# A four-layer vision tower on eight cores: split and reordered steps of its first stages, and attention scores over 32 partitions

### What does this kernel compute?

```python
loc = dwconv(gelu(conv(x, pl_w, pl_b, stride=16)), pl_dw, pl_pw, pl_pwb)     # "pl"
g = gelu(dwconv(gelu(conv(wavelet_packet(x), pg_w1, pg_b1)), pg_dw, pg_pw, pg_pwb))  # "pg"
glob = conv(g, pg_w2, pg_b2)                                                  # "w2"
h = (1 - gate) * loc + gate * glob
h = relu(dwconv(h, f1...)); h = relu(dwconv(h, f2...)); h = dwconv(loc + h, f3...)
t = layernorm(h) * ln_g + ln_b
# layer 0: a recurrence over the tokens (max-stabilised running sums of k and v)
no = maximum(o, u + kt); A = exp(o - no); Bc = exp(u + kt - no); y = (A*p + Bc*vt) / (A*q + Bc)
no2 = maximum(w + o, kt)                   # the running maximum: the scan over k
# layer 1: 8 heads of 24, in thirds q3..q5, k3..k5, v3..v5 of 8 features each
_attn(q4, concat(k3, k4), concat(v3, v4)); _attn(q5, concat(k3, k5), ...); _attn(q5, concat(k4, k5), ...)
# layer 2: 12 heads of 64; layer 3: 12 heads of 16, causal
w = softmax(where(causal, einsum('bhqd,bhkd->bhqk', q, k) * scale, -inf))
```

### Which lines change?

In the tokenizer, the first half of the `w2` product goes ahead of the `pl` product, and one product of zeros goes; ScalarE begins the odd taps of a convolution between the two halves of its input; the two layernorm operations that wait for the late constants move behind the next convolution on ScalarE and on VectorE. In the recurrence, the two halves of k go to two PSUM banks, and each half is evicted and scanned by itself. In the first and third attention, `rows`, the partitions over which the scores contract, is 32 where it was 8 and 16; the added ones hold zeros.

```diff
-            def pointwise(i, conv=None):
+            def pointwise(i, conv=None, parts=(1, 0)):
...
-                for k in (1, 0):
+                for k in parts:
...
-            stay_warm(pe, WARM["tokenizer"][1], 4)
+            pe.wait_ge(S["pw_ev"], 2)
+            pointwise(2, parts=(1,))
             pointwise(1, 1)
-            pe.wait_ge(S["pw_ev"], 2)
-            pointwise(2)
+            pointwise(2, parts=(0,))
...
-            gelu_image(img_b, 4, "pg_b1", 0)
+            gelu_image(img_b, 4, "pg_b1", 0, 0)
             act.wait_ge(S["conv_ev"], 1)
             begin_odd_taps(0)
+            gelu_image(img_b, 4, "pg_b1", 0, 1)
...
             convolved(2, dwo[0][:, 1, :])
-            act.wait_ge(S["consts_loaded"], 16 * 5)
-            act.activation(ln_scale[:, :], row("ln_g"), ACT.Copy, scale=live[:, 0:1])
...
             convolved(3, dwo[1][:, 1, :])
+            act.wait_ge(S["consts_loaded"], 16 * 5)
+            act.activation(ln_scale[:, :], row("ln_g"), ACT.Copy, scale=live[:, 0:1])
...
+            v.wait_ge(S["pw_ev"], 7)
+            conv("f2")
             v.wait_ge(S["consts_loaded"], 16 * 5)
             v.wait_ge(S["zeroed"], 4)
             link(v.scalar_tensor_tensor(ln_shift[:, :], row("ln_b"), live[:, 0:1], clsrow[:, :], ALU.mult, ALU.add))
-            v.wait_ge(S["pw_ev"], 7)
-            conv("f2")
...
-                        m = pe.matmul(ps[0:DH, 2 * i, NT * oh:NT * oh + NT], w_mix[:, s % 2, i, s // 2, oh * DH:oh * DH + DH],
+                        m = pe.matmul(ps[0:DH, 2 * i + (i == 0 and oh), NT * oh:NT * oh + NT],
+                                      w_mix[:, s % 2, i, s // 2, oh * DH:oh * DH + DH],
...
-                m.then_inc(S["kvr_mm"], 1)
+                    if i == 0 or oh == 1:
+                        m.then_inc(S["kvr_mm"], 1)
...
-            act.wait_ge(S["kvr_mm"], 1)
-            act.activation(live_line(kk), k_ps, ACT.Copy).then_inc(S["k_ev"], 1)
             for oh in range(2):
-                ins = act.activation(live_line(kf)[:, oh], k_ps[:, oh], ACT.Identity, bias=col("first", oh))
+                k_ps = chunked(ps[0:DH, oh, 0:2 * NT])[:, oh]
+                act.wait_ge(S["kvr_mm"], oh + 1)
+                act.activation(live_line(kk)[:, oh], k_ps, ACT.Copy).then_inc(S["k_ev"], 1)
+                ins = act.activation(live_line(kf)[:, oh], k_ps, ACT.Identity, bias=col("first", oh))
...
-            v.wait_ge(S["k_ev"], 1)
-            link(v.tensor_tensor_scan(line(omax), line(wst), line(kk), 0.0, ALU.add, ALU.max))
...
             for oh in range(2):
+                v.wait_ge(S["k_ev"], oh + 1)
+                w_half, k_half, o_half = (x[:, oh, :, :].rearrange("p b c -> p (b c)") for x in (wst, kk, omax))
+                link(v.tensor_tensor_scan(o_half, w_half, k_half, 0.0, ALU.add, ALU.max))
...
-        att1 = Attn(2, "a1", 4, 2, 8, 2, 3, 2, 192, 24, 24.0 ** -0.5, (128, 6), 8)
+        att1 = Attn(2, "a1", 4, 2, 32, 2, 3, 2, 192, 24, 24.0 ** -0.5, (128, 6), 8)
...
-        att3 = Attn(6, "a3", 4, 3, 16, 1, 1, 3, 96, 6, 4.0, (DH, 2), 3)
+        att3 = Attn(6, "a3", 4, 3, 32, 1, 1, 3, 96, 6, 4.0, (DH, 2), 3)
```

More of the change, by code:

```diff
@@ L351, in tokenizer_act, with gelu_image @@
             act.wait_ge(S["zeroed"], 2)
[L353 to L357, removed]
+            def gelu_image(img, bank, bias, n, oh):
+                act.wait_ge(S["conv_mm"], n + oh + 1)
+                act.activation(window(img, oh), spread(ps[0:DH, bank + oh, 0:NC]), ACT.Gelu, bias=col(bias, oh))\
+                    .then_inc(S["conv_ev"], 1)
             def convolved(i, dst):
@@ L387, in tokenizer_act @@
             convolved(0, dwo[1][:, 1, :])
-            gelu_image(img_a, 0, "pl_b", 2)
+            gelu_image(img_a, 0, "pl_b", 2, 0)
             act.wait_ge(S["conv_ev"], 3)
             begin_odd_taps(1)
+            gelu_image(img_a, 0, "pl_b", 2, 1)
             for oh in range(2):
@@ L696, in rwkv_act @@
         def rwkv_act(act):
-            k_ps, r_ps = (chunked(ps[0:DH, bank, 0:2 * NT]) for bank in (0, 4))
-            act.wait_ge(S["kvr_mm"], 1)
-            act.activation(live_line(kk), k_ps, ACT.Copy).then_inc(S["k_ev"], 1)
+            r_ps = chunked(ps[0:DH, 4, 0:2 * NT])
             for oh in range(2):
-                ins = act.activation(live_line(kf)[:, oh], k_ps[:, oh], ACT.Identity, bias=col("first", oh))
+                k_ps = chunked(ps[0:DH, oh, 0:2 * NT])[:, oh]
+                act.wait_ge(S["kvr_mm"], oh + 1)
+                act.activation(live_line(kk)[:, oh], k_ps, ACT.Copy).then_inc(S["k_ev"], 1)
+                ins = act.activation(live_line(kf)[:, oh], k_ps, ACT.Identity, bias=col("first", oh))
             ins.then_inc(S["k_ev"], 1)
@@ L705, in rwkv_act @@
                 act.activation(live_line(x), live_line(x), ACT.Exp).then_inc(S["wkv_exp"], 1)
-            act.wait_ge(S["kvr_mm"], 3)
+            act.wait_ge(S["kvr_mm"], 4)
             act_chain.link(act.activation(live_line(er), r_ps, ACT.Exp, scale=-1.0))
@@ L713, in rwkv_dve @@
             link = dve_chain.link
-            k1, v1 = (chunked(ps[0:DH, bank, 0:2 * NT]) for bank in (0, 2))
+            v1 = chunked(ps[0:DH, 2, 0:2 * NT])
             v.wait_ge(S["lines_ready"], 1)
-            v.wait_ge(S["k_ev"], 1)
-            link(v.tensor_tensor_scan(line(omax), line(wst), line(kk), 0.0, ALU.add, ALU.max))
             o0, o1 = omax[:, :, :, 0:T], omax[:, :, :, 1:SL]
             for oh in range(2):
+                v.wait_ge(S["k_ev"], oh + 1)
+                w_half, k_half, o_half = (x[:, oh, :, :].rearrange("p b c -> p (b c)") for x in (wst, kk, omax))
+                link(v.tensor_tensor_scan(o_half, w_half, k_half, 0.0, ALU.add, ALU.max))
                 ins = v.scalar_tensor_tensor(live_line(ea)[:, oh], o0[:, oh], col("decay", oh), o1[:, oh],
@@ L724, in rwkv_dve @@
             v.tensor_tensor(live_line(eb), live_line(kk), o1, ALU.subtract).then_inc(S["wkv_arg"], 1)
-            v.wait_ge(S["k_ev"], 2)
+            v.wait_ge(S["k_ev"], 3)
             link(v.tensor_tensor(live_line(no), live_line(kf), o0, ALU.max))
@@ L728, in rwkv_dve @@
             v.tensor_tensor(live_line(e2), live_line(kf), live_line(no), ALU.subtract).then_inc(S["wkv_arg"], 1)
-            v.wait_ge(S["kvr_mm"], 2)
+            v.wait_ge(S["kvr_mm"], 3)
             v.wait_ge(S["wkv_exp"], 2)
```

### What does the profiler show before the change?

The page is one execution under the profiler, slowest core; times in us unless marked ns, Lnnn a source line. Parts: engine busy times, 40 slices in busy tenths (PEclk is TensorE's granted clock), DMA queues, the critical chain, the costliest instruction groups (busy, mean ns, idle before and its releaser), DMA issues.

```text
span 236.6 us, 4839 instructions; the slowest of 8 cores (232.5 to 236.6 us)
## 1 busy us (share of the span) xinstructions
PE 220.4 (93%) x1972; PEld 170.9 (72%) x1972; DVE 117.9 (50%) x324; ACT 100.0 (42%) x200; POOL 52.6 (22%) x67
## 2 busy tenths in 40 slices
PE   7896999899999999999999999889999899899793
PEld 3794858476768799999585656875967468579683
DVE  1766765823685341131528349695152352554633
ACT  2743326375177340012244359775254305662113
POOL 7888800800000400029494200000000001000000
PEclk9999799999859999999999999999999999999999
DMA  6999999994100285499999084000000000000000
GB/s 154 255 265 284 377 294 338 330 342 140 39 0 3 83 321 136 112 251 245 225 276 278 23 254 195 3 0 0 3 1 0 0 1 3 3 0 0 3 0 13
DMA packets 8933, 31.04 MB, mean 131 GB/s; under 512 B 1184, under 2 KB 2412, under 8 KB 8560
## 3 DMA queue, kind: packets, MB, share of 16 engines
q1 hardware_dynamic: 8768, 30.15, 43.3%
q10 hardware_dynamic: 144, 0.59, 0.8%
HBM read 30.66 MB, written 0.08 MB: 130 GB/s over the span
## 4 chain that ended last, share of the span: by engine, by line
PE 74%; DVE 11%; DMA 6%; SPq 3%; issue 2%; ACT 2%; DVEq 0%; ACTq 0%
PE ps L1210 10%; PE ps L194 8%; PE ps L1257 8%; DMA xt_store<-in_mark 6%; PE ps L1244 5%; PE ps L1476 5%; PE ps L1496 4%; PE ps L867 3%; PE ps L628 2%; PE ps L1465 2%; PE ps L1466 2%; PE ps L908 2%; PE ps L1433 2%; PE ps L857 1%; PE ps L292 1%
## 5 line engine op out<-in xcount | busy, mean ns | idle before, releaser
L194 PE MATMUL ps<-idle 128*128 128x512 bf16 x156 | 42.9, 402 | 1.3 <-POOL idle L1783 1.3
L194 PEld LDWEIGHTS ps<-idle 128*128 128x128 bf16 x156 | 15.6, 103 | 16.4 <-issue 3.4
L189 ACT ACT_TABLE_LOAD x21 | 26.9, 1283 | 1.1 <-PEq L2012 0.7
L1277 ACT ACTIVATE early<-ps 128x408 f32<-128x408 f32 (+2 forms) x18 | 7.6, 423 | 38.3 <-PE ps L1244 30.4
L1210 PE MATMUL ps<-xm,big_w 128*128 128x102 f32 (+1 forms) x192 | 23.4, 271 | 0.0
L1210 PEld LDWEIGHTS ps<-xm,big_w 128*128 128x128 f32 (+1 forms) x192 | 21.6, 182 | 1.1 <-ACT xm L563 0.3
L1336 DVE TENSOR_TENSOR ht<-early,ps 128x408 f32<-128x408 f32 (+2 forms) x18 | 8.5, 471 | 27.4 <-ACT early L1277 19.9
L1257 PE MATMUL ps<-big_w,ht 128*128 128x192 f32 (+1 forms) x96 | 18.4, 331 | 1.3 <-DVE ht L1336 1.3
L1257 PEld LDWEIGHTS ps<-big_w,ht 128*128 128x128 f32 (+1 forms) x96 | 15.3, 190 | 1.6 <-DVE ht L1336 1.5
L1560 POOL TENSOR_TENSOR soft_w_low<-big_w,soft_w_high 97x1536 fp32r<-97x1536 f32 x4 | 13.8, 3440 | 3.5 <-DVE early L1144 3.3
L1809 POOL MEMSET early<- 128x384 f32 x1 | 0.4, 419 | 63.5 <-DVE xn L553 63.5
(11 more groups left out here) (261 smaller groups left out, 425.0 us busy)
## 6 DMA issues: line engine op xcount, KB each, us to landing
big_w<-in_m_up SPq DMA_DIRECT2D x8, 768.0 KB, 18.8
big_w<-in_soft_w SPq DMA_DIRECT2D x8, 576.0 KB
big_w<-in_m_down SPq DMA_DIRECT2D x8, 384.0 KB, 22.0
big_w<-in_m_up SPq DMA_DIRECT2D x8, 288.0 KB, 7.2
attn_w<-in_a_qk SPq DMA_DIRECT2D x1, 1152.0 KB, 6.3
big_w<-in_m_down SPq DMA_DIRECT2D x8, 144.0 KB, 9.6
attn_w<-in_m_shared_up SPq DMA_DIRECT2D x1, 1152.0 KB, 8.2
attn_w<-in_a_qk SPq DMA_DIRECT2D x1, 960.0 KB, 16.3
```

What stands on the lines that cost most here:

```text
L189: act.activation(warm[:, c:c + 1], eps[:, :], fn)
L194: pe.matmul(ps[:, bank, :], idle[:, 0:128], idle, start=True, stop=True)
```

### How long did it take before?

| what | before |
|---|---|
| time, median of 3 runs | 240.67 us (237.51 to 262.35) |
| the profiled execution | 238.43 us, span of its slowest core (core 3) 236.6 us |
| spans of the 8 cores | 232.5 to 236.6 us |
| TensorE busy | 220.4 us, 93% of the span |
| VectorE, ScalarE, GpSimd busy | 117.9, 100.0, 52.6 us |
| products of zeros (`stay_warm`, L194) | 156, 42.9 us |
| chain that ended last | TensorE 74%, VectorE 11%, DMA 6% |

### Faster or slower?

The kernel now needs 0.71% less time.

| | before | after |
|---|---|---|
| time, median of 20 runs | 238.63 us (234.96 to 262.35) | 234.93 us (234.50 to 237.37) |
| ratio of the runs compared | | 0.9929, 95% interval 0.9899 to 0.9958 |
| the profiled execution, its slowest core's span | 238.43 us, 236.6 us (core 3) | 235.34 us, 233.2 us (core 2) |

The changed kernel is a little faster, within 2%: by 0.7% as the runs are compared and by 1.6% of the medians. The ratio takes only runs within 1.5% of the fastest of their kernel; ten of before's 20 lie above that (238.5 us) and none of after's, so it shows less than the medians.

What follows compares the result with a forecast made beforehand. TensorE was taken to set the pace nearly everywhere. Core 3's 236.6 less 1.7, 0.4 and 2.0 gave 232.5, plus 1.8 made 234.3; weighed against 236.3 with the clock drop kept, and load-time spread: 235.3 us, range 233.0 to 239.0.

Steps and rivals of the forecast that it cites:

- The wait for the constants: Tokenizer: ScalarE's layernorm scale waits for late constants, holding the next convolution's eviction; gain about 1.7 us on core 3, 0.5 or nothing elsewhere.
- The split scan of the recurrence: Recurrence: with eviction split, the first half's scan and subtractions run while the second is evicted; 0.4 us on every core.
- The clock behind the scores: First attention: 32 partitions save the clock drop if the clock counts working array; 2.0 us on dropping cores, 6 in 10.
- No cost of the 24 added rows: First attention's scores: matmul time goes by columns, so 32 partitions cost nothing in themselves.
- The reordered products and activations of the tokenizer: Tokenizer: the pointwise reorder saves TensorE 0.4 us, but ScalarE's evictions end at the same moment, so counted as nothing.
- The way to the other side: Clock drop stays and constants, awaited by a TensorE product after the third convolution, still hold one core: 240 us, no change.
- The sum: Core 3: 236.6 less 1.7, 0.4 and 2.0 is 232.5 us; other cores come out alike.
- its two cases: First attention's clock drop gone, 234.3 us, or kept, 236.3 us; the drop's going was given 6 in 10.
- The measure of before: Whole kernel: before's median, 240.67 us, lies above its profiled execution, so over 2% faster is possible, chance 0.36.

### Why the prediction held, and which of its terms missed

The main cause of the measured outcome is that two losses which only some cores had, and which made the slowest core, are gone: the tokenizer's wait for late constants, with the low clock that followed it, and the low clock behind the 8-row scores. On core 3, the slowest before, they were 2.64 and 1.66 us of the 4.0 us that its span fell. Each was taken out and put back by itself, and the stages answer on the cores that had the loss: with 32 partitions in the scores as the only change, no core took over 13.49 us there, and with the constants' two operations as the only move, no core took over 15.34 us from the mixing of the two images to the recurrence's first transposition. In time the parts are not separated. With the wait alone back in the changed kernel the median was 236.34 us, with the scores alone back at 8 partitions 235.86, against 234.93, but these were timed apart, and their ratios to the kernel before (0.9940, 0.9944 and 0.9929) have overlapping intervals. The wait made the latest cores: the slowest core was over 235 us in 7 of 10 runs with the scores alone changed, and in none of 10 with the constants alone moved.

A third loss is left, and the wait that it begins with stands ahead of every changed step: behind a late load of the tokenizer's first weights the clock fell too. One core each in two profiles of variants of the changed kernel had it, with about 2 us more to the first mixing than the next latest core (20.85 against 18.98, and 20.83 against 18.75).

The prediction was 235.3 us, from 233.0 to 239.0, and 234.93 came. It weighed 234.3 us with the full clock behind the scores against 236.3 without. Point by point:

- **The wait for the constants**, put at 1.7 us on core 3 and 0.5 or nothing on the others. The mechanism held, the size was off: 2.64 us on core 3, and 1.18 on core 5 (16.55 us before, 15.37 after), where TensorE had stood idle for 1.59 us. The 1.7 us counted the late start of the eviction alone. Left out was what followed on core 3: TensorE was idle for 2.07 us, and from 26 to 29 us its clock was 0.50. (The prediction calls the product ahead of the wait the first pointwise one; it is the fourth of five, and the times given for it are right.) With the wait put back into the changed kernel, one core lost at least 2.7 us (from the mixing of the two images to the recurrence's first transposition it took 18.19 us, the other cores at most 15.46) behind an idle time of only 0.96 us.
- **The split scan of the recurrence**, put at 0.4 us on every core: the stage to the end of the feed-forward went from 20.35 to 20.38 us down to 20.09 to 20.10, so 0.27. The two scans take 0.37 and 0.36 us, 0.14 more than the one of 0.59, about what is missing.
- **The clock behind the scores**, 2.0 us on the cores that dropped, by the difference of two spans, with 6 chances in 10 that it goes: it went, on all cores. The term was too large: from the first score to the projection core 1 took 1.66 us longer than core 0 (15.14 against 13.48), and core 1 had begun its scores 0.52 us later already, which the difference of the spans also holds. With 32 partitions in the scores alone, all else as before, every core kept the full clock there, so neither the earlier start nor the other orders did it.
- **No cost of the 24 added rows.** It held. Score products of core 0 in the timelines, before with 8 rows and after with 32:

```profile
58.35 0.40 PE L887 MATMUL ps<-early 8*64 8x102 f32 x4
58.57 0.44 PE L888 MATMUL ps<-early 8*64 8x153 f32 x4
```

and after:

```profile
57.72 0.40 PE L892 MATMUL ps<-early 32*64 32x102 f32 x4
57.95 0.44 PE L893 MATMUL ps<-early 32*64 32x153 f32 x4
```

  The Trainium skill, "TensorE: Matmul & The Clock Gate", section "Architectural detail: the array is 16× 32×32, not 1× 128×128", says that a product's place in the array works in strips of 32. The equal times fit that.
- **The reordered products and activations of the tokenizer** were counted as nothing. It held. From the second convolution's products to the third's, the first to read the mixed images, core 6 took 4.10 us before and 4.09 after.
- **The way to the other side**, that a TensorE product behind the third convolution still waits for the constants and holds one core: in the profile after, that product waited on no core.
- **The sum.** Too little for the wait (by 0.9 us), too much for the scan and the clock (by 0.1 and 0.3), and core 3's first stage was 0.5 longer: it ended at 232.6, where the sum for it said 232.5. The slowest core is another one, core 2 with 233.2. That the time came out within 0.4 us is in part luck: these errors lean both ways, and the forecast stood between its two cases.
- **The measure of before.** The forecast thought over 2% possible since the median of three runs, 240.67 us, lay above the profiled execution. Of 20 runs the median was 238.63.

### What carries over to other kernels?

When the slowest of several equal cores sets the time, ask what it lost that the fastest did not, before asking what all of them spend: here the full-clock core gained 0.6 us and the slowest 4.0. A wait of a microsecond on a feeding engine can cost more than itself, since TensorE's clock can fall behind the gap (0.96 us of idle time, and at least 2.7 us lost); so operations that need a late load belong behind the work that does not. Small contractions in slots padded with zeros can take the whole slot for the same product time (0.40 us for four products with 8 rows and with 32), and here that kept the clock.

### What did the runs show of the hardware?

In the first attention the clock fell to 0.50 behind the scores though TensorE was busy in every microsecond of them. The scores are 2.6 us of products of 8 rows by 64 columns. With 8 rows the clock fell on 16 of 24 cores in three profiles, with 16 rows on 3 of 8, with 32 rows on none of 24. The added rows multiply zeros by zeros, so the clock was kept without any more of real work. The Trainium skill, "TensorE: Matmul & The Clock Gate", section "What's actually happening", says that "the default state is throttled, and activity releases the throttle". The tokenizer agrees with that, with 0.50 behind 2.07 us of idle time; behind the scores the profile's busy time is no guide to it, and the number of rows made the difference.

Nor does the length of a gap alone tell whether the clock falls. It fell behind 0.96, 1.26, 1.56 and 2.07 us of idle time in the tokenizer, and it stayed at 1.00 behind 1.59 us (core 5 of the kernel before, waiting for the constants) and 1.94 us (core 5 with the constants alone moved, waiting for the first weights). What else decides is open.

Neither loss is constant: the same kernel, on eight equal cores, kept the clock on two and lost 0.3 to 1.7 us on the other six. In the changed kernel 3 cores of 160 still ended over 235 us, at a mean clock of 0.984 or 0.985; no profile caught one of these, so where that drop lies is open. The half clock behind the wait for the tokenizer's first weights, seen in two profiles of its variants on cores that ended at 235.1 us, is a candidate that was not tested.
